# A CIN tower: field rows stored and reloaded from ScalarE's queue, a third PSUM slot in the prologue, and unread matmuls in tile 0

### What does this kernel compute?

```python
e = jnp.stack([tbl_0[ids[:, 0]], ..., tbl_23[ids[:, 23]]], axis=1)        # 1024 x 24 x 16
Xk = X0 = e
for W in (W0, W1, W2):                                                    # 64 units each
    Wr = W.reshape(24, Xk.shape[1], 64)
    Xk = jnp.einsum('bfd,bhd,fho->bod', X0, Xk, Wr)
    outs.append(Xk.sum(axis=2))
h = jnp.concatenate([jnp.concatenate(outs, axis=1), dense_ctx], axis=1)   # 1024 x 208
h = jnp.maximum(h @ W_top1 + b_top1, 0.0)
h = jnp.maximum(h @ W_top2 + b_top2, 0.0)
y = h @ W_top3
```

### Which lines change?

- The store of `common`'s rows and the loads of `turned` leave SyncE's program and are issued by ACT at fixed places of the step: the store right after the copy into `common`, the loads of the first half three and four items after that, those of the second half two items after the item that frees their buffer. SyncE keeps `units`.
- L1 items stand at 14, 16, 18, 22, 24, 26 of a step instead of 12, 14, 16, 21, 23, 26; in tile 0's step at 20, 21, 22, 24, 25, 26 instead of 17, 19, 21, 24, 25, 26, with `common`, the split and two side rounds later too.
- In the prologue, 18 of the 24 gathered fields are split while the others arrive; the selector matmuls go to three PSUM buffers (`acc2` is the third) in another order, and PE waits less often for a free one.
- `keep_warm` runs contractions of weights into a part of `acc2` that nobody reads: nine before the prologue's transposes, one after them, and eight early in tile 0's step.

```diff
@@ -106,16 +106,24 @@
 SIDE = {0: ("xt", 0), 2: ("xt", 1), 5: ("x2t", 0), 7: ("x2t", 1), 9: ("gram", 0), 11: ("gram", 1),
         13: ("gram", 2), 15: ("gram", 3), 17: ("z3", 0), 21: ("x0t", 0)}
-SIDE_FIRST = {6: ("xt", 0), 8: ("xt", 1), 22: ("x0t", 0)}
+SIDE_FIRST = {9: ("xt", 0), 11: ("xt", 1), 23: ("x0t", 0)}
 SIDE_LAST = {n: s for n, s in SIDE.items() if s[0] != "xt"}
-MIDDLE = Plan((12, 14, 16, 21, 23, 26), (4, 8), (0, 1), SIDE, {20: 2})
-FIRST = Plan((17, 19, 21, 24, 25, 26), (10, 13), (1, 0), SIDE_FIRST, {4: 1, 24: 2})
-BEFORE_LAST = Plan((12, 14, 16, 21, 23, 26), (4, 8), (0, 1), SIDE)
+L1_AT = (14, 16, 18, 22, 24, 26)
+MIDDLE = Plan(L1_AT, (4, 8), (0, 1), SIDE, {20: 2})
+FIRST = Plan((20, 21, 22, 24, 25, 26), (13, 16), (0, 1), SIDE_FIRST, {8: 1, 25: 2})
+BEFORE_LAST = Plan(L1_AT, (4, 8), (0, 1), SIDE)
 FINAL = Plan(side=SIDE_LAST)
 PER_STEP = len(MIDDLE.items)
 assert FIRST.items[-LAG:] == MIDDLE.items[-LAG:] and PER_STEP % PAIR_BUFS == 0 and PRO % PAIR_BUFS == 0
 SUM_AT = 4
+EARLY = 18
+WARM_FROM, WARM_GATHERS, WARM_COPY, WARM_UNITS = 19, 9, 1, 4
+PRO_USES = [("common", 0), 0, 1, 2, ("common", 1), 3, 4, 5]
 TAIL_ROUNDS = [("x2t", 0), ("x2t", 1)] + [("gram", r) for r in range(4)] + [("z3", 0)]
 MLP_COLS = [(0, BLK), (BLK, B - P - BLK), (B - P, P)]
@@ -204,12 +212,16 @@
         ids_in = sem("ids_in")
         const_done = sem("const_done")
         gathered = [sem(f"gathered{s}") for s in range(2)]
+        gather_issued = sem("gather_issued")
+        early_in = sem("early_in")
+        late_in = sem("late_in")
+        early_split = sem("early_split")
         split_step = sem("split_step")
         misc_ready = sem("misc_ready")
         misc_free = sem("misc_free")
         spread_ready = sem("spread_ready")
         common_done = sem("common_done")
-        x0_stored = sem("x0_stored")
+        x0_stored = [sem(f"x0_stored{h}") for h in range(2)]
         turned_in = [sem(f"turned_in{c}") for c in range(L1_CHUNKS)]
         x1_stored = sem("x1_stored")
         units_in = [[[sem(f"units_in{s}_{h}_{j}") for j in range(UNIT_GROUPS)] for h in range(2)] for s in range(2)]
@@ -280,22 +292,31 @@
             body(TILES - 2, 0)
             body(TILES - 1, 1)
+        def pro_source(n):
+            return (spread[1], acc2.rearrange("p a c -> p (a c)"), spread[0], acc2.rearrange("p a c -> p (a c)"),
+                    spread[0], spread[1])[n]
+        def split_fields(eng, par, lo, hi, done, base):
+            src = emb[par][:, :].rearrange("p (f d) -> p d f", f=F)[:, :, lo:hi]
+            r = rest[:, :].rearrange("p (d f) -> p d f", f=F)[:, :, lo:hi]
+            part = [parts[:, :, k * F + lo:k * F + hi] for k in range(PARTS)]
+            eng.tensor_copy(part[0], src).then_inc(done, 1)
+            eng.wait_ge(done, base + 1)
+            eng.tensor_tensor(r, src, part[0], ALU.subtract).then_inc(done, 1)
+            eng.wait_ge(done, base + 2)
+            eng.tensor_copy(part[1], r).then_inc(done, 1)
+            eng.wait_ge(done, base + 3)
+            eng.tensor_tensor(part[2], r, part[1], ALU.subtract).then_inc(done, 1)
         def split(eng, t, par):
-            src = emb[par][:, :].rearrange("p (f d) -> p d f", f=F)
-            r = rest[:, :].rearrange("p (d f) -> p d f", f=F)
-            eng.wait_ge(gathered[par], (t - par) * (8 * F) + 16 * F)
-            after(eng, common_done, 2 * t)
-            eng.tensor_copy(parts[:, :, 0:F], src).then_inc(split_step, 1)
-            eng.wait_ge(split_step, 4 * t + 1)
-            eng.tensor_tensor(r, src, parts[:, :, 0:F], ALU.subtract).then_inc(split_step, 1)
-            eng.wait_ge(split_step, 4 * t + 2)
-            eng.tensor_copy(parts[:, :, F:2 * F], r).then_inc(split_step, 1)
-            eng.wait_ge(split_step, 4 * t + 3)
-            eng.tensor_tensor(parts[:, :, 2 * F:3 * F], r, parts[:, :, F:2 * F], ALU.subtract)\
-                .then_inc(split_step, 1)
+            eng.wait_ge(gathered[par], (t - par) * (8 * F) + par * (16 * F))
+            eng.wait_ge(common_done, 2 * t)
+            split_fields(eng, par, 0, F, split_step, 4 * t)
         block = ctx.enter_context(nc.Block())
@@ -325,29 +346,9 @@
                     sp.dma_start(units[slot][:, j, h * HALF:(h + 1) * HALF], rows.to_broadcast([UNITS, FIELDS, HALF]))\
                         .then_inc(units_in[slot][h][j], 16)
-            def turn_fields(t, h):
-                sp.wait_ge(common_done, 2 * t + h + 1)
-                for first, rows in ((0, F), (F, X0_ROWS - F)):
-                    sp.dma_start(x0_dram[h][first:first + rows, :],
-                                 common[0:rows * J_CHUNK:J_CHUNK, h * HALF:(h + 1) * HALF]).then_inc(x0_stored, 16)
-                sp.wait_ge(x0_stored, 64 * (t - 1) + 32 * (h + 1))
-                for c in range(L1_CHUNKS):
-                    if h == 1:
-                        sp.wait_ge(pairs_done, item(t - 1, plan(t - 1).items.index(("L1", c, 0, 0))) + 1)
-                    elif t >= 2:
-                        sp.wait_ge(pairs_done, item(t - 2, plan(t - 2).items.index(("L1", c, 0, 1))) + 1)
-                    rows = x0_dram[h][c * J_CHUNK:c * J_CHUNK + F, :].rearrange("f (j x) -> f j x", j=1)
-                    steps = [list(d) for d in rows.ap]
-                    steps[1] = [HALF, J_CHUNK]
-                    sp.dma_start(turned[c][:, :], bass.AP(rows.tensor, rows.offset, steps)).then_inc(turned_in[c], 16)
             for h in range(2):
                 spread_units(0, 0, h)
             for t in range(1, TILES):
-                for h in range(2):
-                    turn_fields(t, h)
                 for h in range(2):
                     spread_units(t, t % 2, h)
@@ -367,7 +368,8 @@
                     pool.indirect_dma_start(
                         out=e3[:, f, :], out_offset=None, in_=tables[f],
                         in_offset=bass.IndirectOffsetOnAxis(ap=ids_sb[:, t, f:f + 1], axis=0),
-                    ).then_inc(gathered[t % 2], 16)
+                        **({"engine_sem": gather_issued} if t == 0 and f == WARM_FROM else {}),
+                    ).then_inc(gathered[t % 2] if t else early_in if f < EARLY else late_in, 16)
             pool.wait_ge(ids_in, 16)
@@ -401,19 +403,20 @@
                                   x1_bank(tile, h)[:, :].rearrange("p (k d r) -> p k r d", d=D, r=8),
                                   AX_X, ALU.add).then_inc(z1_done, 1)
-            split(dve, 0, 0)
+            dve.wait_ge(early_in, EARLY * 16)
+            split_fields(dve, 0, 0, EARLY, early_split, 0)
+            dve.wait_ge(late_in, (F - EARLY) * 16)
+            split_fields(dve, 0, EARLY, F, split_step, 0)
             for n, what in enumerate(L1_ITEMS):
                 dve.wait_ge(common_done, what[3] + 1)
-                if n == 5:
-                    dve.wait_ge(x1_done, 1)
-                dve.wait_ge(spread_ready, 2 + n + 1)
-                product(n, what, spread[n % 2], 0, n % PAIR_BUFS)
-                if n == 5:
-                    sum_x1(0, 0)
+                dve.wait_ge(spread_ready, PRO_USES.index(n) + 1)
+                product(n, what, pro_source(n), 0, n % PAIR_BUFS)
+            dve.wait_ge(x1_done, 1)
+            sum_x1(0, 0)
             def body(i, slot):
                 z1_at = plan(i).l1_last[0] + LAG + 2 if has_next(i) else None
@@ -487,6 +490,27 @@
                 act.wait_ge(spread_ready, number + 1)
                 copy(common[:, h * HALF:(h + 1) * HALF], spread[buf][0:COMMON_ROWS, :]).then_inc(common_done, 1)
+            def store_fields(i, h):
+                act.wait_ge(common_done, 2 * (i + 1) + h + 1)
+                for first, rows in ((0, F), (F, X0_ROWS - F)):
+                    act.dma_start(x0_dram[h][first:first + rows, :],
+                                  common[0:rows * J_CHUNK:J_CHUNK, h * HALF:(h + 1) * HALF]).then_inc(x0_stored[h], 16)
+            def turn_fields(i, h, c):
+                if c == 0:
+                    act.wait_ge(x0_stored[h], 32 * (i + 1))
+                if h == 1:
+                    act.wait_ge(pairs_done, item(i, plan(i).items.index(("L1", c, 0, 0))) + 1)
+                elif has_last(i):
+                    act.wait_ge(pairs_done, item(i - 1, MIDDLE.items.index(("L1", c, 0, 1))) + 1)
+                rows = x0_dram[h][c * J_CHUNK:c * J_CHUNK + F, :].rearrange("f (j x) -> f j x", j=1)
+                strides = [list(d) for d in rows.ap]
+                strides[1] = [HALF, J_CHUNK]
+                act.dma_start(turned[c][:, :], bass.AP(rows.tensor, rows.offset, strides)).then_inc(turned_in[c], 16)
             def take_x1(last_item, tile, h, bank):
                 after(act, x1_stored, 64 * (tile - 1) + 32 * (h + 1))
@@ -507,7 +531,7 @@
             take(0, ("xt", 0), 1, -1)
             take(1, ("xt", 1), 1, -1)
             for h in range(2):
-                take_common(h, h, h)
+                take_common(PRO_USES.index(("common", h)), h, h)
             for h in range(2):
```

(62 more changed lines are left out.)

### What does the profiler show before the change?

The page is one execution under the profiler, slowest core; times in us unless marked ns, Lnnn a source line. Parts: engine busy times, 40 slices in busy tenths (PEclk is TensorE's granted clock), DMA queues, the critical chain, the costliest instruction groups (busy, mean ns, idle before and its releaser), DMA issues. The chain is left out here.

```text
span 456.0 us, 6457 instructions
## 1 busy us (share of the span) xinstructions
PE 374.2 (82%) x2436; PEld 140.4 (31%) x2436; DVE 303.1 (66%) x305; ACT 127.7 (28%) x228; POOL 194.7 (43%) x196
## 2 busy tenths in 40 slices
PE   0005947994898879989998999899899998999997
PEld 0002201221243224412441243234323432443554
DVE  1003439787757986699689949994999499982000
ACT  1003000330332332233223424223413241127433
POOL 5777777777777877757706770000000000000000
PEclk9999975997999999999999999899989999999999
DMA  7000088356776677677767875776587548700000
GB/s 204 7 7 7 9 205 201 81 160 180 172 193 181 177 191 169 179 210 188 173 190 197 195 178 166 196 186 176 190 202 196 161 158 207 186 2 0 1 0 0
DMA packets 27203, 64.76 MB, mean 142 GB/s; under 512 B 7247, under 2 KB 10759, under 8 KB 27180
## 3 DMA queue, kind: packets, MB, share of 16 engines
q1 hardware_dynamic: 21036, 62.87, 51.4%
q0 software_dynamic: 6144, 1.59, 3.6%
HBM read 58.06 MB, written 6.38 MB: 141 GB/s over the span
## 5 line engine op out<-in xcount | busy, mean ns | idle before, releaser
L395 DVE TENSOR_TENSOR pairs<-spread,units 128x1024 f32<-128x1024 f32 x192 | 223.0, 1213 | 17.7 <-DMA units<-x_dram 12.1
L367 POOL DMA_INDIRECT emb<-in_tbl,ids_sb x192 | 194.5, 1013 | 78.0 <-issue 57.6
L593 PE MATMUL acc<-pairs,w_sb 128*64 128x512 f32 x768 | 199.2, 622 | 15.3 <-DVE pairs L395 14.2
L395 DVE TENSOR_TENSOR pairs<-turned,common 120x1024 f32<-120x1024 f32 x42 | 51.2, 1219 | 45.2 <-DMA turned<-x_dram 33.6
L593 PEld LDWEIGHTS acc<-pairs,w_sb 128*64 128x64 f32 x768 | 45.3, 138 | 106.0 <-DVE pairs L395 53.1
L593 PE MATMUL acc<-pairs,w 120*64 120x512 f32 x180 | 54.4, 690 | 12.2 <-DVE z L400 6.2
L567 PE MATMUL spread<-x0parts,sel 72*128 72x512 bf16 (+1 forms) x140 | 46.5, 421 | 10.9 <-DVE pairs L395 8.8
L455 ACT ACTIVATE x<-acc 128x512 f32<-128x512 f32 x31 | 18.6, 599 | 120.3 <-PE acc L593 120.3
L610 PE MATMUL misc<-ident_b,parts 128*72 128x128 bf16 x120 | 10.4, 234 | 40.0 <-DVE parts L297 37.2
L468 ACT ACTIVATE x0diag<-misc,mask 128x384 f32<-128x384 f32 x64 | 31.7, 611 | 15.4 <-PE misc L613 14.7
L628 PEld LDWEIGHTS misc<-x0diag,x2t 128*64 128x64 f32 x512 | 26.0, 137 | 18.8 <-issue 16.5
(11 more groups left out here) (38 smaller groups left out, 142.8 us busy)
## 6 DMA issues: line engine op xcount, KB each, us to landing
units<-x_dram SPq DMA_DIRECT2D x64, 512.0 KB, 7.8
turned<-x_dram SPq DMA_DIRECT2D x42, 480.0 KB
x_dram<-x SPq DMA_DIRECT2D x32, 128.0 KB
emb<-in_tbl,ids_sb POOLq DMA_INDIRECT x192
x_dram<-common SPq DMA_DIRECT2D x14, 96.0 KB
x_dram<-common SPq DMA_DIRECT2D x14, 56.0 KB
w_sb<-in_w SPq DMA_DIRECT2D x2, 384.0 KB
wt_sb<-in_wt SPq DMA_DIRECT2D x1, 512.0 KB, 5.8
```

What stands on the lines that cost most here:

```text
L367: pool.indirect_dma_start(out=e3[:, f, :], out_offset=None, in_=tables[f], in_offset=bass.IndirectOffsetOnAxis(ap=ids_sb[:, t, f:f + 1], a ...
L395: dve.tensor_tensor(pairs[buf][0:rows, :], source[0:rows, :], other[0:rows, h * HALF:(h + 1) * HALF], ALU.mult).then_inc(pairs_done, 1)
L593: last = pe.matmul(acc[half * H:(half + 1) * H, :], w, pairs[buf][0:rows, half * BLK:(half + 1) * BLK], start=first, stop=final)
```

### How long did it take before?

| | |
|---|---|
| median of 3 runs | 457.49 us (454.12 to 457.82) |
| profiled execution: time, span | 457.85 us, 456.0 us |
| PE busy | 374.2 us (82%) |
| DVE busy | 303.1 us (66%) |
| ACT busy | 127.7 us (28%) |
| DMA moved | 64.76 MB, 142 GB/s over the span |

### Did it help?

New time over old: 1.1145, so slower.

The changed kernel takes 510.4 us (median of 10 runs, 505.03 to 513.33) against 457.66 us before: ratio 1.1145, 95% interval 1.1093 to 1.1196. It is 11% slower; 430 us was forecast. Ratios leave out the slower executions of a kernel, which show a lower granted clock, so a ratio can differ a little from the quotient of the two medians.

The account below looks back on a forecast made before the run. The prediction took DVE and PE to limit the loop in turn. From 457.5 us it subtracted 17 (six steps), 8 (prologue) and 3 (tile 0), giving 429.5, rounded to 430 us; range 414 to 447.

Parts of the forecast that it names:

- With a queue of their own the rows should land before item 14: Loop steps: loads of `turned`, issued only at 134.16 behind `units` loads on SyncE, should land before item 14 once moved.
- 2.9 us saved in each of six steps: Loop: a step of 44.4 us was to become 41.5 us, 17 us saved over six steps.
- DVE's stop of 6 us: DVE's wait for `turned` before a step's first L1 product; taking it off 44.4 us left about 38 us of work.
- `units` come earlier too: Loop steps: layer 1's store no longer stands behind `turned`, so `units` were to arrive earlier; no separate size given.
- 8 us, all on the path: Prologue: PE kept running, early split and third PSUM slot move the first L2 product from 63.17 to about 55.
- tile 0, "3 us": Tile 0's step: PE idle for 6.20 us and contracting slowly at 108.60; 3 us were to be gained.
- The slower side: Loop: late store makes ACT hold up `misc`, 4 us lost in each of six steps, about 470 us; slower given 0.04.

### Why was the prediction wrong?

**The main cause.** The loss is in the place of the DMA issues, and of a wait for a store to land, in the program of ScalarE (ACT). Before the first copy of a product of layer 3 (`gram`) ACT had to wait (1.0 and 3.1 us in the two steps looked at) for the store of the field rows to land and then to spend about 4 us on issuing five DMAs, 0.75 to 0.8 us each. TensorE (PE) needs that copy to have its PSUM bank free, stood still for 3.7 to 6.6 us in each of six steps, and behind each of these waits ran at half clock for some microseconds: eight matmuls took 2.86 to 3.68 us instead of 1.88. A step of the loop grew from 44.4 to 53.5 us. With only the three loads of the first half moved behind the first two `gram` copies, everything else of the change kept, the kernel took 464.9 us (457.8 to 465.6) instead of 510.4, and a step 46.6 us. The step of the prediction that failed first is that its sum has no term for ACT: it took 2.9 us off every step for the queue of their own and put what ACT pays for it at nothing. With ACT's queue and the later places of the L1 items a step became 9.1 us longer.

The Trainium skill says the same of the queue, in "DMA: Bandwidth & Descriptors", section "Issuing engines are not separate DMA queues": DMAs of all issuing engines share the same 16 DMA engines and interleave, and issuing from several engines saves only issue time. The trace agrees: under a `units` load (269 GB/s and a DMA share of 0.99 from 171.76 to 180.08 us) a store issued at 171.76 us on its own queue was seen landed at 180.08, 8.3 us later, and on SyncE's queue before the change the same store took 7.9 to 9.5 us. The Trainium skill's "PSUM — Partial Sum Buffer", section "Engine vs sequencer instructions", calls ScalarE's queue strict FIFO; the `gram` copy that starts at 185.41 us, 0.1 us after the last issue, although the matmuls that it copies had ended by 178.5 us, agrees.

**"With a queue of their own the rows should land before item 14", and "2.9 us saved in each of six steps".** The first half held in its outcome and not by its reason. VectorE's (DVE's) waits for these rows fell from 33.6 to 2.6 us, but the queue did little for it: with ACT's queue and the L1 items at their old places the waits were 39.4 us, with SyncE's queue and the later places 11.2. The rows do not land sooner on a queue of their own (8.3 to 8.8 us from the store's issue to the first load's, against 7.9 to 9.5 before); DVE asks for them later.

The second half failed, even without ACT's part: with the DMAs back on SyncE but the L1 items at their new places the step was 46.2 us, not 41.5. The step that failed is taking DVE's stop of 6 us for time on the path. PE was busy for 15.0 of 15.0 us from 170 to 185 us in the kernel before; it lost only 0.3 to 1.9 us by that stop. Over 140 to 380 us it was busy for 221.3 of 240 us, 40.9 us of a step of 44.4, where the prediction took its work for nearly DVE's 38; a step of 41.5 us left it almost no wait at all. DVE's wait moved to the selector matmul of its next item, which stands behind the same side rounds in PE's program. DVE's waits for these matmuls were 29.5 us with the prologue and the later places alone, and before and after

```profile
DVE pairs L395 <- PE spread L567: 13.8, 7, 6.6
```

```profile
DVE pairs L397 <- PE spread L597: 76.8, 20, 10.1
...
DVE pairs L397 <- DMA turned<-x_dram: 2.6, 2, 1.6
```

**"`units` come earlier too."** They came later. DVE's waits for them were 12.1 us before and 21.7 to 23.6 us in each of the three kernels with the later L1 places, 10.7 and 11.4 us in the two that have the new prologue and the old places. With the last L1 item of the first half at 18 instead of 16, its copy out of PSUM stands behind ACT's eight copies of `x0diag` (3.96 us): it starts at 153.57 us, behind `x0diag` at 149.77, where before the change it started at 147.30, ahead of `x0diag` at 148.65. The store and loads of `units` follow it. PE idled 1.7 to 3.4 us for that, as its timelines suggest, and in some steps fell to the low clock. With ACT's queue the later places cost 4.2 us a step (53.5 against 49.3 us). Without it the traces show about 2 us (46.2 against 44.1), but this is not firm: of four runs with the DMAs back on SyncE and the later places three took 464 to 471 us and one 455.2, where the prologue alone took 448.8 to 459.1.

**The prologue, "8 us, all on the path", and tile 0, "3 us".** For the prologue the mechanism was right and the size a little high: the first L2 product came 6.5 us earlier in the changed kernel. Of 11 us forecast for both, about 3 us reached the end: with the prologue, tile 0's plan and the unread contractions alone the ratio was 0.9931. Nothing shows the 3 us for tile 0. The stop of 6.20 us that its step was to lose was still there, 6.74 us with these parts alone, and from the first L2 product to the second tile's first L1 product 79.3 us passed instead of 75.9 (76.1 with ACT's queue and the old places). Nor is the prologue's gain certain: in the one traced execution of these parts alone it fell to half clock and the product came only 0.9 us earlier. Where the rest went in the faster runs stays open.

**The slower side.** The prediction named the right mechanism, ACT holding up `misc` (the PSUM bank of the side rounds) because a store lands late, at 4 us a step and about 470 us, and gave slower 0.04. Two things were not costed: the issues themselves, about 4 us in front of the copy, which could have been counted from the diff (SyncE's own issues of the same loads show 2.40 us for three), and the half clock behind each wait, some 3 us (in the step at 240 us: 3.68 instead of 1.88 us for eight matmuls, and three shorter groups that together lost 1.5 us), which nearly doubles the price of a wait of 3.85 us. The two parts also do not simply add: in the traced executions, with the old places ACT's queue cost 5.2 us a step (49.3 against 44.1), with the new ones 7.3 us (53.5 against 46.2).

### What carries over to other kernels?

Before moving DMA issues to an engine that also frees buffers, write down its program for one period, with each issue and each wait for a landing as time, and look at which engine waits for the first copy behind them. Compare too how long the store takes to land on either queue: here a queue of its own made it no faster. An engine that is 28% busy can still be on the path between any two of its copies; put issues where it idles anyway. And where two engines limit in turn, the stop of one is worth only what the other loses by it.

### What did the runs show of the hardware?

- An issue of one of these DMAs held ACT for 0.75 to 0.8 us. That time is in no engine's busy share: ACT's busy time was 127.7 us before and after.
- Each of the six waits of PE for `gram`, 3.68 to 6.64 us, was followed by a stretch at the lower clock. After the wait of 3.85 us the granted clock was 0.57 for 8 us, with eight matmuls in 3.68 us instead of 1.88. After the wait of 4.41 us the first round still took 0.93 us, near full speed, and the eight matmuls behind it 3.25 us (granted clock 0.57 from 350.2 to 353.4 us). Shorter waits did not always end so: behind one of 2.42 us two selector matmuls took 1.10 us, behind one of 2.54 us 0.64 us. Over 140 to 380 us the granted clock was 0.99 before and 0.91 after.
- A store of the field rows was seen landed 8.3 to 8.8 us after its issue on ACT's queue and 7.9 to 9.5 us after it on SyncE's, in the steps of the loop.
- With the unread contractions ahead of it, the prologue ran at the full clock in four of five traces (first L1 contraction 1.08 us, 1.98 before the change) and at half clock in one (1.97 us, granted clock 0.50 from 45 to 58 us) with the same code. They did not keep the clock up every time, and no run shows the new prologue without them.
